# A third transposed chunk in a bank of its own, and four engines' orders rewritten around the first convolution

**Profile.** How to read it: one execution, slowest core, us unless ns; L and a number is a source line. 1 busy time by engine, 2 the same in 40 slices (tenths; PEclk the granted TensorE clock), 3 DMA queues, 4 the chain that set the end, 5 groups by cost and what they waited for, 6 DMA issues and landing times.

```text
span 363.0 us, 7698 instructions; the slowest of 8 cores (360.7 to 363.0 us)
## 1 busy us (share of the span) xinstructions
PE 343.8 (95%) x2524; PEld 300.2 (83%) x2524; DVE 274.2 (76%) x1068; ACT 215.5 (59%) x724; POOL 177.4 (49%) x254
## 2 busy tenths in 40 slices
PE   4998999998889999999999999999999999999995
PEld 3887778886678899899989998998988787798784
DVE  4738789996577988777778776787873397899944
ACT  3556887998535255445654522654443478799941
POOL 2144344577963557644554541476521225267580
PEclk9999999999999999999999999999999999999999
DMA  7943500000240038040018022003002000000001
GB/s 192 243 123 85 157 0 3 3 2 2 67 132 0 1 64 79 35 129 4 0 26 149 2 68 64 3 1 108 2 0 67 0 3 1 2 24 24 35 33 67
DMA packets 13079, 18.12 MB, mean 50 GB/s; under 512 B 880, under 2 KB 13040, under 8 KB 13040
## 3 DMA queue, kind: packets, MB, share of 16 engines
q1 hardware_dynamic: 12896, 17.44, 19.8%
q10 hardware_dynamic: 144, 0.20, 0.2%
HBM read 16.06 MB, written 1.57 MB: 49 GB/s over the span
## 4 chain that ended last, share of the span: by engine, by line
PE 70%; DVE 15%; ACT 10%; issue 3%; DMA 1%; POOL 0%; SPq 0%; DVEq 0%
PE bank L349 16%; PE bank L351 15%; PE bank L350 15%; ACT probs L750 6%; PE bank L612 4%; PE bank L627 4%; DVE probs L1121 4%; PE bank L625 4%; ACT probsT L759 2%; PE bank L481 2%; PE bank L463 2%; PE bank L602 2%; DVE row_abs L1131 2%; DMA x<-x_in 1%; PE bank L671 1%
## 5 line engine op out<-in xcount | busy, mean ns | idle before, releaser
L349 PE MATMUL bank<-weights_high,odd_high 128*128 128x384 f32 x240 | 82.7, 344 | 0.0
L351 PE MATMUL bank<-weights_high,odd_low 128*128 128x384 f32 x240 | 80.6, 336 | 0.0
L350 PE MATMUL bank<-weights_low,odd_high 128*128 128x384 f32 x240 | 80.5, 335 | 0.0
L750 ACT ACTIVATE probs<-probs,neg_row_max 128x128 f32<-128x128 f32 x192 | 74.6, 398 | 6.3 <-DVE row_abs L1131 6.3
L985 POOL TENSOR_TENSOR probs<-probs,inv_kept 128x512 f32<-128x512 f32 x48 | 48.6, 1041 | 48.9 <-DVE inv_kept L1139 48.9
L859 ACT ACTIVATE probsT<-bank,o_sum 128x384 f32<-128x384 f32 x24 | 14.0, 583 | 72.1 <-DVE bank L1303 72.1
L1121 DVE CUSTOM_DVE_ANT_0 probs<-adj,bank 128x128 f32<-128x128 f32 x192 | 43.5, 281 | 6.6 <-PE bank L463 6.4
L349 PEld LDWEIGHTS bank<-weights_high,odd_high 128*128 128x128 f32 x240 | 45.2, 188 | 0.2 <-issue 0.2
L350 PEld LDWEIGHTS bank<-weights_low,odd_high 128*128 128x128 f32 x240 | 45.1, 188 | 0.0
L351 PEld LDWEIGHTS bank<-weights_high,odd_low 128*128 128x128 f32 x240 | 45.0, 188 | 0.0
L1008 POOL TENSOR_SCALAR o_var_eps<-o_squares,denom_eps 128x1 f32<-128x1 f32 x24 | 6.3, 265 | 66.4 <-ACT probsT L859 66.4
(11 more groups left out here) (106 smaller groups left out, 816.4 us busy)
## 6 DMA issues: line engine op xcount, KB each, us to landing
weights<-weight SPq DMA_DIRECT2D x17, 576.0 KB, 4.7
vectors<-vector SPq DMA_DIRECT2D x19, 192.0 KB, 7.8
x<-x_in SPq DMA_DIRECT2D x8, 192.0 KB, 7.4
y_out<-x SPq DMA_DIRECT2D x8, 192.0 KB, 1.9
adj<-adj_in SPq DMA_DIRECT2D x2, 256.0 KB, 10.2
consts<-consts_in ACTq DMA_DIRECT2D x1, 192.0 KB, 3.1
```

The lines of the kernel that those rows point to most:

```text
L349: pe.matmul(to, left_high, right_high, start=c == 0, stop=False)
L350: pe.matmul(to, left_high, right_low, start=False, stop=False)
L351: return pe.matmul(to, left_low, right_high, start=False, stop=c == CHUNKS - 1)
L750: ins = act.activation(probs[:, a % AHEAD, h], probs[:, a % AHEAD, h], ACT.Exp, scale=-1.0, bias=neg_row_max[:, a % AHEAD, h:h + 1], accum ...
```

**Old kernel.**

| | before |
|---|---|
| time, median of 3 runs | 365.21 us (364.6 to 365.69) |
| profiled execution, time and span of the slowest core | 365.1 us, 363.0 us |
| PE busy | 343.8 us (95%) |
| DVE busy | 274.2 us (76%) |
| ACT busy | 215.5 us (59%) |
| POOL busy | 177.4 us (49%) |

**Computes.**

```python
h = relu(layernorm(x)); x = x + attention0(h, adj)      # 12 heads of 32, bias 2*adj
h = relu(layernorm(x)); x = x + conv1(h, adj)
h = relu(layernorm(x)); x = x + conv2b(conv2a(h, adj), adj)   # two layers
h = relu(layernorm(x)); x = x + attention3(h, adj)      # bias adj
# attention: softmax(q k^T * scale + bias) v, then Wo and bo
# conv: attn = softmax(h h^T / sqrt(384)) * adj, its rows scaled to sum 1;
#   ctx = upper(attn) @ (h Wl + bl) + diag(attn) * (h Ws + bs) + lower(attn) @ (h Wr + br)
#   relu(layernorm(ctx) * gamma + beta)
```

**Patch.** In the last two steps of each attention pass the third chunk goes to a score bank that nothing else uses by then, and waits for that bank alone; the first convolution's right-hand product, whose bank this is in the early pass, waits for the copy of the last such chunk. ACT instead of DVE copies the first chunk of those steps. From early step 5 (the sixth) to the first convolution the orders are new: DVE makes the heads' remainder ahead of the moments and the inverted sums; DVE rounds weight 4 and splits weights 5 and 6, which ACT and POOL did; POOL adds the output bias of steps 5 and 6 one step later, after the next graph's normalisation, and the deviations of steps 5 to 7 come one step later as well.

```diff
...
 SPLIT_IN_STEP = {5: 4, 6: 5, 7: 6, 9: 7, 11: 8, 13: 9, 17: 10, 19: 11, 21: 12, 25: 13, 26: 14, 28: 15}
 VECTORS = 5
-PROBS_BY_VECTOR = ((5, 1), (6, 0), (6, 2), (7, 0), (7, 2))
+PROBS_BY_VECTOR = ((5, 1), (6, 2), (7, 2))
 AHEAD, VALUES_AHEAD = 3, 2
...
+        def third_apart(t, m):
+            return t >= GRAPHS - VALUES_AHEAD and m == CHUNKS - 1
         def uses_of_pair(late):
             first = [] if late else ([("h", 0, 2)] + [("q", 0, m) for m in range(CHUNKS)]
                                      + [("k", 0, m) for m in range(CHUNKS)])
...
             begin += [("q", 1, m) for m in range(CHUNKS)] + [("k", 1, 0)]
             steps = []
             for t in range(GRAPHS):
-                steps += [("t", t, m) for m in range(CHUNKS)]
+                steps += [("t", t, m) for m in range(CHUNKS) if not third_apart(t, m)]
                 if t + VALUES_AHEAD < GRAPHS:
                     steps.append(("v", t + VALUES_AHEAD, 0))
                 if t == 0:
...
             return bank_of(n // 2, "h", n % 2, c)
         def probsT_bank(a, m):
+            if third_apart(a % GRAPHS, m):
+                return score_bank[3] if a >= GRAPHS else score_bank[1]
             return bank_of(a // GRAPHS, "t", a % GRAPHS, m)
         def attnT_at(c):
...
             def transpose_probs(a, m):
                 pe.wait_ge(probs_ready, CHUNKS * a + m + 1)
-                wait_free(a // GRAPHS, "t", a % GRAPHS, m)
+                if not third_apart(a % GRAPHS, m):
+                    wait_free(a // GRAPHS, "t", a % GRAPHS, m)
+                elif a % GRAPHS == GRAPHS - VALUES_AHEAD:
+                    pe.wait_ge(scores_kept, CHUNKS * GRAPHS * (a // GRAPHS + 1))
+                else:
+                    wait_probsT(a - 1, m)
                 for g in range(PER_CHUNK):
                     mm = pe.transpose(probsT_bank(a, m)[:, g * 128:(g + 1) * 128],
                                       probs[:, a % AHEAD, m * PER_CHUNK + g], ident)
...
                 project(c, 0, left_bank, left_kept, left_made)
             def project_right(c):
+                if c == 0:
+                    wait_probsT(GRAPHS - 1, CHUNKS - 1)
                 project(c, 1, right_bank, right_kept, right_made)
             def project_own(c):
...
             transpose_g(1)
             transpose_attn(0)
-            wait_probsT(GRAPHS - 1, CHUNKS - 2)
-            wait_probsT(GRAPHS - 1, CHUNKS - 1)
+            wait_probsT(GRAPHS - 1, 0)
+            wait_probsT(GRAPHS - 1, 1)
             for c in range(CONVS):
                 convolution_step(c)
             start_attention(GRAPHS)
...
             def attention_step(u, a):
                 t = a % GRAPHS
-                keep_probsT(a, 0)
+                if t + VALUES_AHEAD < GRAPHS:
+                    keep_probsT(a, 0)
                 if t == 0:
                     keep_probsT(a, 1)
                     keep_probsT(a, 2)
...
                     keep_probsT(a, 2)
                     normalise_of_step(u - 1)
                     exponentials(a + 2, 2)
-                    if u in SPLIT_IN_STEP:
-                        round_weight(SPLIT_IN_STEP[u])
                     return
                 round_headsT(a - 1)
                 if t + VALUES_AHEAD < GRAPHS:
                     exponentials(a + 2, 1)
-                keep_probsT(a, 1)
+                else:
+                    keep_probsT(a, 0)
                 if a == GRAPHS - 2:
                     keep_gT(0)
+                keep_probsT(a, 1)
                 keep_probsT(a, 2)
                 if t + VALUES_AHEAD < GRAPHS:
                     exponentials(a + 2, 2)
                 if t + AHEAD < GRAPHS:
                     exponentials(a + 3, 0)
                 if u == FIRST_CONV - 1:
-                    round_weight(SPLIT_IN_STEP[u])
                     conv_exponentials(0)
                 if FIRST_CONV - VALUES_AHEAD <= u < FIRST_CONV:
+                    round_weight(SPLIT_IN_STEP[u])
                     normalise_of_step(u - 1)
-                if u == FIRST_CONV - 2:
-                    round_weight(SPLIT_IN_STEP[u])
                 if a == LAST:
                     round_last_headsT()
                 elif t + 1 == GRAPHS:
...
                     split_gT(0)
                 if a % GRAPHS + 1 < GRAPHS:
                     normalise_probs(a + 1)
-                add_out_bias(a)
-                if GRAPHS - 3 <= u < FIRST_CONV:
+                if a == GRAPHS - 3:
                     split_weight(SPLIT_IN_STEP[u])
-                    deviation_in_step(u)
+                elif a == GRAPHS - 2:
+                    add_out_bias(a - 1)
+                    deviation_in_step(u - 1)
+                elif a == GRAPHS - 1:
+                    add_out_bias(a - 1)
+                    deviation_in_step(u - 1)
+                    add_out_bias(a)
+                else:
+                    add_out_bias(a)
             def split_gT(c):
                 pool.wait_ge(gT_rounded, c + 1)
...
                     out_deviation(c - 1)
                 else:
                     split_gT(1)
+                    deviation_in_step(u - 1)
                 if c + 2 < CONVS:
                     split_gT(c + 2)
                 split_third(u - 1, 0)
...
                     add_bias(a + 3, 2)
                     find_abs(a + 3, 2)
                     return
+                if t > 1:
+                    keep_y(a - 2)
+                split_headsT(a - 1)
                 if a == GRAPHS - 3:
                     moments_in_step(u - 1)
-                if t > 1:
-                    keep_y(a - 2)
-                if t + 1 < GRAPHS and t + AHEAD >= GRAPHS:
-                    invert_sums(a + 1)
-                keep_probsT(a, 0)
-                split_headsT(a - 1)
-                if t + AHEAD < GRAPHS:
+                if t + 1 < GRAPHS:
                     invert_sums(a + 1)
                 keep_probsT(a, 1)
                 keep_probsT(a, 2)
...
                     add_bias(a + AHEAD, 2)
                     keep_v(a + VALUES_AHEAD)
                     find_abs(a + AHEAD, 2)
-                elif t + VALUES_AHEAD < GRAPHS:
+                elif a == GRAPHS - 3:
+                    moments_in_step(u)
+                    round_weight(SPLIT_IN_STEP[u])
+                if GRAPHS - AHEAD <= t < GRAPHS - VALUES_AHEAD:
                     keep_v(a + VALUES_AHEAD)
                 if u == FIRST_CONV - 1:
                     conv_max(0)
                     attention_rows(0)
-                if GRAPHS - 3 <= u < FIRST_CONV:
+                if GRAPHS - 2 <= u < FIRST_CONV:
+                    split_weight(SPLIT_IN_STEP[u])
+                if u == FIRST_CONV - 2:
                     moments_in_step(u)
...
                     scale(c - 1)
                 if c % GRAPHS == 0:
                     dve.wait_ge(vectors_loaded[pass_of_conv(c)], 16 * len(vectors_in[pass_of_conv(c)]))
+                if c == 0:
+                    split_attn(0)
+                    split_headsT(GRAPHS - 1)
+                    keep_y(GRAPHS - 2)
                 keep_side(c, left, left_bank, BL, left_made, left_kept)
                 if c == 0:
-                    split_attn(0)
                     keep_side(c, right, right_bank, BR, right_made, right_kept)
+                    moments_in_step(u - 1)
                     conv_max(1)
                 if not last:
                     weigh_with_adj(c + 1)
...
             start_attention(0)
             for a in range(GRAPHS):
                 attention_step(a, a)
-            split_headsT(GRAPHS - 1)
-            keep_y(GRAPHS - 2)
             for c in range(CONVS):
                 convolution_step(FIRST_CONV + c, c)
             end_convolution()
```

**Forecast.** PE was taken to bound the kernel, busy 95% of the span, so only its gaps could be won: 1.6 us early plus 1.1 us late, 2.7 us, giving 362.6 us, with a range of 360.9 to 364.6 us.

**After the run.** The edit hardly moved the run time (+0.37%).

The changed kernel takes 366.36 us (median of 8 runs, 365.57 to 367.43) against 365.14 us before in the same comparison: a ratio of 1.0037, with an interval of 1.0020 to 1.0054. It is slower by about 1.2 us; the prediction was 362.6 us. In the runs further down, single executions of 404 to 408 us, in which the cores of one die were granted only 0.82 to 0.85 of the clock, are left out of the ratios.

The account below looks back on a forecast made before the run.

Parts of the forecast that it names:

- The three old waits of 1.8, 1.4 and 1.1 us: PE's early gaps before shared-bank transposes, a head projection and the second Gram product: waits on DVE's order, to go or mostly go.
- GpSimd becomes the narrow place and ScalarE's normalisation holds the rounding of the heads: Steps 5 to 7: POOL runs gapless from about 85.8 us; ACT's normalisation waits for it, ahead of rounding step 6's heads.
- The length of that chain: On POOL: normalisations of 3.04 us twice, split 2.63, remainder about 1.0, bias 1.0; over, with the reciprocal deviation, about 97.2 us.
- A wait costs its own length: Whole kernel: PE is busy 95% of the span, so the change can win only the gaps in PE's list.
- The late pass gains 1.1 us: Last two late steps: the third chunk's wait of 0.44 us goes in each, with some restart, 0.5 to 0.65 us each.
- The early sum of 1.6 us gained: Early pass: 0.5 us up to the projection of step 6's heads, plus 1.1 us before the second Gram product.
- The other side: POOL's chain a further microsecond or two late, moved moments delaying exponentials, early loss outweighing late 1.1 us: 366.5 us; chance 0.09.

**Why the prediction was wrong.**

The main cause of the slowdown: in step 7 of the new order TensorE waits 2.9 us for a chain on GpSimd, ScalarE and VectorE, and then runs with a lowered granted clock, 0.63 and 0.60 from 97 to 102 and to 106 us on the slowest core. With the output bias of step 5 ahead of the normalisation and the rounding of the heads ahead of ScalarE's normalisation, all else kept, the kernel took 361.87 us against 366.36 for the changed one; with the wait kept and filled with useless products, so that only the clock was restored, 364.12 us. By their ratios to the kernel before, the orders cost 4.1 us, of which 2.1 go with the clock.

- **The three old waits of 1.8, 1.4 and 1.1 us go: right, with a remainder.** (The first of them was the sum of two, 1.4 and 0.4 us.) The transposes wait 0.3 us, a second short wait of 0.3 us is left at the head projections, and no Gram product waits. But later on, at the first convolutions, two waits of 0.8 and 0.4 us stand where there was one of 0.2 us, so 1.0 us comes back. The prediction had named a cause of this only as a risk: the layernorm moments moved into the first convolution hold its exponentials back. They do: ScalarE waits 1.1 us there for the deviation that GpSimd makes from those moments, with the exponentials next in its list, and TensorE's 0.8 us is the wait for what follows from them.
- **GpSimd becomes the narrow place and ScalarE's normalisation holds the rounding of the heads: right.** The chain ran as described without a gap and began when estimated (84.73 us on core 1, which is 85.84 in the count of core 7 of the kernel before, against 85.8), and ScalarE stood idle for 6.45 us ahead of the normalisation that comes before that rounding.
- **The length of that chain: too short by 1.6 us.** It was summed from two normalisations of 3.04 us, the time without a neighbour. They took 3.55 and 4.15 us, 1.6 us more in all, beside the cast and the split of weights that VectorE took over in the same change. So the head projection behind the chain started 1.0 us later than before, counted from a common row, where a start 0.5 us earlier had been summed. With that split moved away the second normalisation took 3.03 us again and the kernel 364.34 us; for the cast beside the first this was not tested. The kernel before had already shown such a hold: a VectorE operation on 128 x 1 elements took 2.28 us there, until a weight split on GpSimd ended, and takes 0.16 us in the changed kernel. The prediction used it to expect the Gram product's wait to go, but not for the neighbours that the change made. The Trainium skill's page "SBUF — State Buffer", section "Who interferes with whom", says that an operation of VectorE with two inputs in SBUF, or in a mode that uses both of its ports, and one of GpSimd that reads SBUF exclude each other, and that the one that comes second waits. The trace agrees, in both directions: in the run with the split moved, that split of 1.35 us on VectorE, which began first, made a bias addition on GpSimd take 2.15 instead of 1.0 us, and in the changed kernel a VectorE operation on 128 x 12 elements took 2.17 us instead of 0.18, until a weight split on GpSimd ended.
- **A wait costs its own length: the step that failed most.** The prediction took TensorE's work as fixed, so that only gaps in its list could change the time, and its sum gave a long wait ahead of the projection no price beyond the time itself. After 2.9 us of it TensorE's products started 0.32 us apart instead of 0.17 to 0.18. Filling the wait was worth 2.1 us (0.57% of 365 us), and in other executions of the changed kernel, four cores that kept a mean clock of 0.999 had spans of 360.4 to 360.8 us, where cores with 0.991 had 362.7 to 364.9. Before, waits of 1.4 us passed at a granted clock of 1.00. The Trainium skill's page "TensorE: Matmul & The Clock Gate", section "HAM oscillation — how this bites in real kernels", tells of the same kind of loss: idle time lets the clock fall, and the next work starts at the low rate. This trace agrees, with 0.63 and 0.60 granted in the two stretches behind the wait.
- **The late pass gains 1.1 us, 0.5 to 0.65 in each of the last two steps: right.** On core 5 these two steps gave back 0.64 and 0.65 us, and 1.4 us came back in the last three steps together.
- **The early sum of 1.6 us gained: wrong.** Aligned on core 5 (a Gram product of the first convolutions, counted from a VectorE row in step 4), the filled kernel loses 0.9 us there instead of gaining 1.6. The difference of 2.5 us is the 1.6 us of the longer chain and the 1.0 us of new waits, within 0.1. The clock adds 1.3 us on core 5 (39.5 against 38.2 us from row to row) and 2.4 us on core 1 (40.6 against 38.2), where it stayed low longer. The time is that of the slowest core. (The forecast of 2.7 us in all would be 362.5 us from the 365.21 before, not 362.6; the tenth decides nothing.)
- **The other side.** The way to a slower kernel that the prediction named, a chain on GpSimd one or two microseconds later than summed, did happen, and so did the hold on the exponentials named with it, and its price of 366.5 us is near the 366.36 measured. That nearness is luck: without the clock these two are not enough, as the filled kernel, with the same late chain and the same hold, is faster than the kernel before (0.9980). The way had been given a chance of 0.09.

**What to carry to other kernels.**

When an order moves work from one engine to another, time the neighbours again: an operation's duration from a trace holds only beside the neighbours that it had there. Then compare the length of the new longest wait with the old ones, and not their sum alone: one wait of 2.9 us, with 2.1 us lost to the clock behind it, outweighed four that sum to 4.3 us and of which none is longer than 1.4. If such a wait can't be removed, a few products that nobody reads may hold the clock up; here they did, and as they ended before the wait did, the next product started no later.

**What the runs showed of the hardware that was not expected.**

- The loss of clock differs between cores that ran the same program and waited the same 2.9 us: in the profiled execution the mean granted clock is 0.994 or 0.995 on five cores and 0.991 on cores 1 and 3, and core 5 had 0.69 and 0.96 from 97 to 102 and to 106 us where core 1 had 0.63 and 0.60. Which core is hit harder isn't explained here; one slow core sets the time. (Core 7's mean of 0.990 holds a second fall that has nothing to do with the change's wait: 0.79 from 8 to 16 us, at the kernel's start, where its longest wait was 1.57 us.)
- The length of a wait alone doesn't decide it: in the kernel with VectorE's split moved, a wait of 2.6 us was followed by a granted clock of 0.66 to 0.71 on five cores and of 1.00 on three. With 2.9 us all eight cores fell in the profiled execution, but in two others of the same kernel four cores kept a mean of 0.999. Three waits that sum to 1.3 us, of at most 0.6 us each, left core 1 at 1.00.
- The lengthened operations were held, not slowed in proportion: beside VectorE's weight split the normalisation lost 1.1 us, all of it in the first of its three instructions; a bias addition of 1.0 us lost 1.15 us beside the same split; and an operation on 128 x 12 elements lost 2.0 us beside GpSimd's split.
